# Cross-attention and a routed FFN on one core: two heads a slot, context loaded by channels, up weights issued ahead of down weights

## The chip, the cores and the metric

The kernel is written for Trainium2 and runs on one core. The metric is the device time of the program in microseconds (us). A core has five engines with queues of their own: TensorE (PE; its weight loads are shown apart as PEld), VectorE (DVE), ScalarE (ACT), GpSimd (POOL) and SyncE (SP), which here issues most DMAs. They meet only at semaphores. The matrix products write into PSUM, eight banks of 512 float32 per partition; all else lies in SBUF.

## The reference, cut to what matters

There are 64 batches of 128 tokens with 128 channels, and for each batch a context of 120 keys. All data is float32.

```python
# x (64, 128, 128), ctx (64, 120, 128); 16 heads of depth 8; 8 experts, top 2, inner 938
x = x + xattn(layernorm(x), ctx)
x = x + ffn(layernorm(x))

# xattn
q, k, v = split(xn @ Wq + bq), split(ctx @ Wk + bk), split(ctx @ Wv + bv)
attn = softmax(q k^T / sqrt(8))
out = concat(attn v) @ Wo + bo

# ffn: a shared SwiGLU and, for each token, its two best experts
swiglu(x) = (silu(x @ G^T) * (x @ U^T)) @ D^T
probs = softmax(x @ gate^T); top two, divided by their sum + 1e-8
out = swiglu_shared(x) + sum over the two experts e: weight_e * swiglu_e(x)
```

## The kernel before

**Attention stage.** The 64 batches go in 32 pairs. `pairs_of` writes out the first two and the last two pairs and loops over the rest two at a time; each engine has a function `body(n, ...)` that gives its own order of work, and this order is written by hand. While pair n is in its attention, the same body also runs the shared FFN and the routing of pair n-1 and prepares queries, keys, values and maxima of pair n+1.

For one pair the chain is: x is normalised (`xn`, VectorE), x and the context are transposed on TensorE (`inputsT`, L911) and copied to `xT` (ScalarE), and queries, keys and values are multiplied out (`queries`, `keys_values`). `q_out` (L607, VectorE) writes `q_masked`, in which each of the four heads of a 32-row group is zero outside its own channels. `scores_of` (L932) multiplies queries by keys for the row maxima (`maximum`, VectorE). `max_split` (L342, GpSimd) lays the maxima out in a rounded part and a remainder, `max_transposed` (L942) transposes them and ScalarE copies them to `maxT`. `scores_transposed` (L948) then makes the scores with the keys on the partitions, minus the maxima: four plain products of keys and queries and four rounded (float32r) products of minus ones and maxima, summed in four banks. ScalarE takes their exponentials in two halves per batch (`exps`), `pv` (L958) multiplies by the values, with each head in a slot of 32 rows, of which 9 are used: 8 channels and the sum of the exponentials. The result is copied (`oT`), transposed per batch (`heads_of`), divided by the sums (`normalise`), transposed again (`o_full`) and projected (`project`).

**PSUM.** Four banks hold the scores, three (`ring`) go round among all other steps, one (`b_y`) collects the shared FFN's output. A step that writes a bank must wait for those who read it before.

**Routing.** `router_pick` and `router_rows` (VectorE) find each token's two experts and rows; `rows_out` (L368, GpSimd) stores the token rows with four indirect DMAs per pair. In GpSimd's body it stands ahead of `max_split` for the next pair.

**Routed stage.** 71 tiles of 256 rows, each with one expert. For each tile SP loads the rows, the up weights (949 KB) and the down weights (512 KB). ScalarE and VectorE split the up weights of the next tile into a rounded part (`up_high`) and a remainder (`up_low`), one piece in each of the first four steps of the tile before. TensorE works through eight steps of gate and up products and eight of down products; `rowsT` (L1152) transposes the next tile's rows in step 4. ScalarE's pieces and its silus stand in one queue. On SP, each load waits for its own event: the rows for the additions of three tiles before, the up weights for the split of the tile before (`low_ready`), the down weights for the end of the tile two before (`y_b_done`).

The functions in question and those that call them:

Of the kernel before, what the change touches and what calls it, by code (L numbers as in the profile page):

```python
# [12 lines left out]
P = 128  # L13
# [4 lines left out]
SLOT = 32  # L18
LOW_AT = 16
# [30 lines left out]
def build(nc, t):  # L50
# [3 lines left out]
    with ExitStack() as ctx:  # L54
# [11 lines left out]
        def columns(packed, widths):  # L66
# [27 lines left out]
        ctx_in = [sb(f"ctx_in{n}", [KEYS, 2, D]) for n in range(2)]  # L94
# [6 lines left out]
        xT = sb("xT", [D, 2 * P + 2 * KEYS])  # L101
        q_masked = [sb(f"q_masked{n}", [D, 2, IN_GROUP, P]) for n in range(2)]
        kT = [sb(f"kT{n}", [D, 2 * KEYS]) for n in range(2)]
        v_heads = [sb(f"v_heads{n}", [KEYS, 2, HEADS, SLOT]) for n in range(2)]
# [4 lines left out]
        oT = [sb(f"oT{b}", [P, GROUPS * P]) for b in range(2)]  # L109
# [52 lines left out]
        b_x2, b_router = ring[0], ring[2]  # L162
        b_gate_up = (ring[0], ring[2], ring[1], ring[1], ring[2], ring[1], ring[2], ring[0])
# [10 lines left out]
            "inT_done", "xT_ready", "q_done", "kv_done", "q_ready", "k_ready", "v_ready",  # L174
# [11 lines left out]
            "rows_high_ready", "gate_up_b_done", "silu_b_done", "hidden_b_done", "y_b_done", "weighted_done")}  # L186

# [15 lines left out]
        def _(sp):  # L203
# [3 lines left out]
            def load_ctx(n, p):  # L207
                sp.dma_start(ctx_in[p][:], t["ctx"][bass.ds(n * 2, 2), :, :].rearrange("b p d -> p b d")).then_inc(s[f"ctx_loaded{p}"], 16)
# [98 lines left out]
            for slot in range(IN_LAST):  # L307
                tile_loads(TURNS - 1, slot)
# [113 lines left out]
        def _(act):  # L422
            act.wait_ge(s["consts_loaded"], 16 * N_CONSTS)

            def xT_out(n):
                act.wait_ge(s["inT_done"], n + 1)
                act.activation(xT[:], b_in[:, 0:2 * P + 2 * KEYS], ACT.Copy).then_inc(s["xT_ready"], 1)

            def k_out(n, p):

                act.wait_ge(s["kv_done"], n + 1)
                act.activation(kT[p][:], b_kv[:, 2 * D:2 * D + 2 * KEYS], ACT.Identity, bias=bk).then_inc(s["k_ready"], 1)

            def v_out(n, p):
                act.wait_ge(s["kv_done"], n + 1)
                act.activation(v_heads[p][:, :, :, 0:DEPTH].rearrange("k b h e -> k (b h) e"),
                               b_kv[0:KEYS, 0:2 * D].rearrange("k (h e) -> k h e", e=DEPTH), ACT.Copy).then_inc(s["v_ready"], 1)
# [13 lines left out]
            def oT_out(n, b):  # L451
                act.wait_ge(s["pv_done"], 2 * n + b + 1)
                act.activation(oT[b][:], b_pv[b][:], ACT.Copy).then_inc(s["oT_ready"], 1)
# [42 lines left out]
            def body(n, p, half, number):  # L496
# [93 lines left out]
        def _(dve):  # L590
# [31 lines left out]
            def normalise(n, b):  # L622
                dve.wait_ge(s["heads_done"], 2 * n + b + 1)
                by_head = b_heads[b][:].rearrange("p (h e) -> p h e", e=SLOT)
                dve.reciprocal(inv_sum[:, b, :].unsqueeze(2), by_head[:, :, DEPTH:DEPTH + 1]).then_inc(s["inv_sum_done"], 1)
# [633 lines left out]
```

## Time and profile before

| what | value |
|---|---|
| median of 3 runs | 1439.08 us (1437.07 to 1439.51) |
| the profiled execution | 1439.47 us, span 1437.6 us |
| mean granted clock of TensorE | 0.992 of full speed |
| TensorE busy (products / weight loads) | 95% / 87% |
| VectorE, ScalarE, GpSimd busy | 69%, 59%, 35% |
| HBM traffic | 126.07 MB read, 25.21 MB written |

The span falls into a start of about 27 us, 32 pairs up to about 750 us, and 71 routed tiles from about 766 us to the end. The share of busy time does not say what a stage waits for; that is read from the stage itself. Products are pipelined, so the distance between the starts of two steps says more than the duration of one product.

### The profile page before, as it was taken

To read this page: it belongs to the slowest core of one execution; us is meant where nothing else is said; L and a number is where in the kernel's file an instruction comes from. 1 tells how busy PE (TensorE), PEld (TensorE's weight loads), DVE (VectorE), ACT (ScalarE), POOL (GpSimd) and SP (SyncE) were. 2 spreads that over 40 slices of the span, in tenths; PEclk is the share of its full clock that TensorE was granted. 3 is DMA by queue.
4 is the path that set the end of the run, shared out by engine and by line. 5 is a ranking of instruction groups with operands and counts; after the bars stand their busy time and mean duration, and the time that the engine had idled before them with its cause. 6 is when DMAs were issued, how large, how long until landed. Compare 5 with 4: busy or idle time off the path is not lost.

```text
span 1437.6 us, 42385 instructions
## 1 busy us (share of the span) xinstructions
PE 1368.7 (95%) x14379; PEld 1255.0 (87%) x14379; DVE 995.2 (69%) x2981; ACT 843.6 (59%) x1826; POOL 497.5 (35%) x695
## 2 busy tenths in 40 slices
PE   5799999999999999999988999999999999999997
PEld 3688888888888888888777999999999999999997
DVE  4677777777777777777655666666666666666674
ACT  3576665766657666576554555555555555555553
POOL 1233433334343343433321333333333333333333
PEclk9999999999999999999998999999999999999999
DMA  4210100101101011010044766666667666666763
GB/s 142 38 33 24 37 29 26 31 24 36 29 26 31 24 36 29 26 32 23 22 77 142 196 194 185 183 193 192 186 191 196 195 195 184 185 190 180 194 192 81
DMA packets 97026, 151.77 MB, mean 106 GB/s; under 512 B 9568, under 2 KB 76256, under 8 KB 96992
## 3 DMA queue, kind: packets, MB, share of 16 engines
q1 hardware_dynamic: 72448, 133.48, 30.3%
q0 software_dynamic: 24544, 17.84, 8.0%
q8 instruction: 20, 0.33, 0.1%
q14 instruction: 14, 0.11, 0.0%
HBM read 126.07 MB, written 25.21 MB: 105 GB/s over the span
## 4 chain that ended last, share of the span: by engine, by line
PE 64%; DVE 10%; issue 8%; ACT 6%; DMA 6%; SPq 2%; POOL 1%; DVEq 0%; ACTq 0%; POOLq 0%
PE scores L906 28%; PE ring L906 13%; PE b_y L1028 11%; PE ring L1028 8%; DMA up_raw<-in_up_all 5%; DVE q_masked L610 3%; ACT probsT L448 2%; DVE hiddenT L725 2%; PE ring L945 2%; ACT L533 1%; PE ring L1155 1%; ACT silu L480 1%; DVE row_max L618 1%; PE ring L989 1%; ACT up_high L494 1%
## 5 line engine op out<-in xcount | busy, mean ns | idle before, releaser
L410 POOL DMA_INDIRECT out_rows<-weighted,rows_in x142 | 220.8, 1555 | 455.3 <-DVE weighted L874 413.2
L906 PE MATMUL scores<-x_high,up_high 128*128 128x256 f32 (+1 forms) x1080 | 352.4, 326 | 1.0 <-DVE x_low L862 1.0
L1028 PE MATMUL b_y<-down_tile,hiddenT 128*128 128x128 f32 x1904 | 300.1, 280 | 12.2 <-DVE hiddenT L725 11.2
L906 PE MATMUL scores<-x_high,up_low 128*128 128x256 f32 (+1 forms) x1080 | 303.7, 281 | 0.0
L906 PE MATMUL scores<-x_low,up_high 128*128 128x256 f32 (+1 forms) x1080 | 303.1, 281 | 0.0
L564 ACT ACTIVATE silu<-scores 128x256 f32<-128x256 f32 x497 | 189.4, 381 | 176.5 <-PE scores L906 174.7
L725 DVE TENSOR_TENSOR hiddenT<-scores,silu 128x256 f32<-128x256 f32 x504 | 211.3, 420 | 118.0 <-ACT silu L564 115.4
L1028 PEld LDWEIGHTS b_y<-down_tile,hiddenT 128*128 128x128 f32 x1904 | 252.6, 191 | 36.3 <-DVE hiddenT L725 17.9
L744 DVE TENSOR_TENSOR up_low<-up_raw,up_high 128x476 fp32r<-128x476 f32 (+1 forms) x284 | 183.4, 647 | 74.3 <-ACT up_high L494 72.1
L906 PEld LDWEIGHTS scores<-x_high,up_high 128*128 128x128 f32 (+1 forms) x1080 | 204.4, 189 | 1.4 <-issue 1.4
L906 PEld LDWEIGHTS scores<-x_low,up_high 128*128 128x128 f32 (+1 forms) x1080 | 205.1, 190 | 0.0
L494 ACT ACTIVATE up_high<-up_raw 128x476 fp32r<-128x476 f32 (+1 forms) x284 | 169.0, 596 | 61.2 <-DMA up_raw<-in_up_all 56.4
L906 PEld LDWEIGHTS scores<-x_high,up_low 128*128 128x128 f32 (+1 forms) x1080 | 202.5, 188 | 0.0
L374 POOL DMA_INDIRECT routed_rows<-rows,row_to x128 | 126.9, 992 | 197.4 <-DVE row_to L720 165.3
L618 DVE TENSOR_REDUCE row_max<-scores 128x8 f32<-128x960 f32 x128 | 147.3, 1152 | 32.5 <-PE scores L906 32.3
L1028 PE MATMUL ring<-down_tile,hiddenT 128*128 128x128 f32 x980 | 150.1, 275 | 7.6 <-DVE hiddenT L725 7.2
L906 PE MATMUL ring<-x_high,up_high 128*128 128x256 f32 (+1 forms) x465 | 149.5, 322 | 0.0
L480 ACT ACTIVATE silu<-ring 128x256 f32<-128x256 f32 x217 | 83.2, 383 | 108.5 <-PE ring L906 105.2
L448 ACT ACTIVATE probsT<-scores 120x1024 f32<-120x1024 f32 x128 | 127.2, 1020 | 24.7 <-PE scores L906 23.8
L1028 PEld LDWEIGHTS ring<-down_tile,hiddenT 128*128 128x128 f32 x980 | 129.6, 190 | 10.3 <-DVE hiddenT L725 10.0
L725 DVE TENSOR_TENSOR hiddenT<-ring,silu 128x256 f32<-128x256 f32 x217 | 91.8, 423 | 62.1 <-ACT silu L480 58.1
L906 PE MATMUL ring<-x_low,up_high 128*128 128x256 f32 (+1 forms) x465 | 130.1, 280 | 0.0
(145 smaller groups left out, 2350.6 us busy)
## 6 DMA issues: line engine op xcount, KB each, us to landing
up_raw<-in_up_all SPq DMA_DIRECT2D x72, 949.0 KB, 5.3
down_tile<-in_down_all SPq DMA_DIRECT2D x72, 512.0 KB, 3.3
rows_in<-routed_rows SPq DMA_DIRECT2D x71, 130.0 KB, 2.8
x_in<-in_x SPq DMA_DIRECT2D x32, 128.0 KB, 2.4
out_rows<-out_tile SPq DMA_DIRECT2D x32, 128.0 KB, 1.8
ctx_in<-in_ctx SPq DMA_DIRECT2D x32, 120.0 KB, 2.3
out_rows<-weighted,rows_in POOLq DMA_INDIRECT x142, 4.3
routed_rows<-shape_consts SPq DMA_DIRECT2D x8, 260.0 KB, 6.2
```

The costliest lines, as they stand in the source:

```text
L374: pool.indirect_dma_start(routed[:, :], bass.IndirectOffsetOnAxis(row_to[b][k][:, 0:1], 0), rows[:, b, k, :], None).then_inc(s["scattered" ...
L410: pool.indirect_dma_start(out[:, :], bass.IndirectOffsetOnAxis(rows_in[slot][:, h, AT_TOKEN:].bitcast(I32), 0), weighted[slot % 2][:, h, : ...
L448: act.activation(probsT[b][:, columns_], scores[0:KEYS, columns_], ACT.Exp, scale=DEPTH ** -0.5)\
L480: ins = act.activation(silu[step % 4][:], bank_[:, 0:WIDE], ACT.Silu)
L494: act.activation(up_high[n][:, pieces[piece]], up_raw[n][:, pieces[piece]], ACT.Copy).then_inc(s["high_ready"], 1)
L564: ins = act.activation(silu[step % 4][:], bank_[:, 0:WIDE], ACT.Silu)
L610: dve.scalar_tensor_tensor(q_masked[p][:, b, :, :], b_q[:, b * P:(b + 1) * P].unsqueeze(1).broadcast_to([D, IN_GROUP, P]), bq, head_mask.u ...
L618: dve.tensor_reduce(row_max[b][:, half * 8:(half + 1) * 8].rearrange("p (g j) -> p g j", j=IN_GROUP), banks[:, :, 0:IN_GROUP * KEYS].rearr ...
L725: ins = dve.tensor_tensor(hiddenT[step % 4][:], bank_[:, WIDE:2 * WIDE], silu[step % 4][:], ALU.mult)
L744: dve.tensor_tensor(up_low[n][:, pieces[piece]], up_raw[n][:, pieces[piece]], up_high[n][:, pieces[piece]], ALU.subtract)\
L906: return pe.matmul(o_, l_, r_, start=start, stop=stop)
L1028: last = pe.matmul(to[:, h * D:(h + 1) * D], hidden_[:, h * P:(h + 1) * P], down[:, step * D:(step + 1) * D], start=step == 0 and h == 0, ...
```

## The change

**Two heads a slot.** A slot of 32 columns now carries two heads of 16. The values of a pair of heads lie in three half slots: first head, zeros, second head. The first head's product uses half slots 1 and 2, the second's half slots 2 and 3, and the second is added to the first in the same 32 rows. Both batches of a pair fit one bank (`b_pv`), with one copy to `oT`, four transposes instead of eight (`heads_of`), and one reciprocal and one product for both batches (`normalise`).

**Context by channels.** The context arrives transposed from the host (`ctxT`). `inputs_keys` transposes only x and multiplies the keys out at once; `values` follows behind the queries. `xT` holds x alone. SP's context load waits for the values instead of the transposes.

**The maxima's product first.** In `scores_transposed` the four rounded products of the maxima open the sums, the four plain ones close them.

**Orders.** TensorE's body puts the first half of the first batch's value product ahead of the second batch's transposed scores and the other half behind them; the heads' transposes stand once, behind the first gate and up products. The three ring banks change names. ScalarE copies the keys right behind `xT` and `oT` ahead of the table load. VectorE normalises once and moves the second hidden product in front of the second maximum.

**Up weights ahead.** SP issues the up weights of tile t+1 between the rows and the down weights of tile t.

TensorE, inside the loop over pairs, from the first transposes for the next pair to its values, before (q_masked and kT are queries and keys, maxT the maxima, probsT the exponentials, ring the three shared banks; a line without an operand only waits or counts):

```order
L916 MATMUL ring<-shape_consts,xn 128x128 x2
L918 MATMUL ring<-shape_consts,ctx_in 128x120 x2
L960 REGISTER_ALU
L906 MATMUL ring<-probsT,v_heads 32x128 x8
L960 REGISTER_ALU
L906 MATMUL ring<-probsT,v_heads 32x128 x8
L906 MATMUL scores<-q_masked,kT 120x512 x4
L906 MATMUL scores<-maxT,minus_ones 120x512 x4
L906 MATMUL ring<-xT,small_weights 128x256
L906 MATMUL ring<-xT,small_weights 128x240
L906 MATMUL ring<-small_weights,xT 120x128 x2
L971 MATMUL ring<-shape_consts,oT 128x128 x4
```

The same place now:

```order
L925 MATMUL ring<-shape_consts,xn 128x128 x2
L926 ISA
L916 MATMUL ring<-ctxT,small_weights 128x240
L968 REGISTER_ALU
L972 MATMUL ring<-probsT,v_heads 32x128 x8
L1070 REGISTER_ALU
L916 MATMUL scores<-maxT,minus_ones 120x512 x4
L916 MATMUL scores<-q_masked,kT 120x512 x4
L972 MATMUL ring<-probsT,v_heads 32x128 x8
L916 MATMUL ring<-xT,small_weights 128x256
L916 MATMUL ring<-small_weights,ctxT 120x128 x2
L1012 REGISTER_ALU
```

The key product stands where the context's transposes stood, only eight of the first batch's sixteen value products are left ahead of the second batch's scores, and the first batch's transposes of oT are gone from this place.

VectorE, in the same loop, from behind the router's rows to the last of the second maximum and the second hidden product, before (row_max are the maxima, inv_sum and o belong to the normalisation):

```order
L625 RECIPROCAL inv_sum<-ring 128x16
L627 TENSOR_TENSOR o<-ring,inv_sum 128x128
L618 TENSOR_REDUCE row_max<-scores 128x8
L732 ISA
L725 TENSOR_TENSOR hiddenT<-ring,silu 128x256
L625 RECIPROCAL inv_sum<-ring 128x16
L627 TENSOR_TENSOR o<-ring,inv_sum 128x128
L618 TENSOR_REDUCE row_max<-scores 128x8
L732 REGISTER_ALU
L725 TENSOR_TENSOR hiddenT<-ring,silu 128x256
```

The same place now:

```order
L625 TENSOR_REDUCE row_max<-scores 128x8
L742 ISA
L735 TENSOR_TENSOR hiddenT<-ring,silu 128x256
L633 RECIPROCAL inv_sum<-ring 128x32
L636 TENSOR_TENSOR o<-ring,inv_sum 128x256
L742 REGISTER_ALU
L735 TENSOR_TENSOR hiddenT<-ring,silu 128x256
L625 TENSOR_REDUCE row_max<-scores 128x8
```

The first normalisation is gone, the other one takes both batches, and the second hidden product stands ahead of the second maximum.

SP, at the start of the routed stage, behind the last store of the shared output, before (expert_i is the table that gives a tile's expert):

```order
L255 DMA out_rows<-out_tile 128x2x128
L282 TENSOR_LOAD expert_i
L282 ISA x2
L283 ISA
L283 DMA down_tile<-in_down_all 128x1024
L271 TENSOR_LOAD expert_i
L271 ISA x2
L272 ISA
L272 DMA up_raw<-in_up_all 128x1898
```

The same place now:

```order
L260 DMA out_rows<-out_tile 128x2x128
L276 TENSOR_LOAD expert_i
L276 ISA x2
L277 ISA
L277 DMA up_raw<-in_up_all 128x1898
L287 TENSOR_LOAD expert_i
L287 ISA x2
L288 ISA
L288 DMA down_tile<-in_down_all 128x1024
```

The up weights of tile 2 stand ahead of the down weights of tile 1; from here on, and in the loop behind it, every up load is one tile further on than the down load that follows it.

The diff, cut to its core:

```diff
-        b_in, b_q, b_kv = ring[0], ring[2], ring[0]
-        b_pv, b_heads = (ring[1], ring[2]), (ring[1], ring[1])
-        b_full, b_wo = ring[0], ring[2]
-        b_max = (ring[0], ring[1])
+        b_in_k, b_q, b_v = ring[0], ring[2], ring[0]
+        b_pv, b_heads = ring[1], ring[0]
+        b_full, b_wo = ring[2], ring[1]
+        b_max = (ring[2], ring[0])
...
-                    sp.wait_ge(s["inT_done"], n + 1)
+                    sp.wait_ge(s["v_done"], n + 1)
                     load_ctx(n + 2, p)
...
+            load_up(0, 2)
             load_down(0, 1, True)
             for slot in range(2, UNROLL):
-                load_up(0, slot)
+                load_up((slot + 1) // UNROLL, (slot + 1) % UNROLL)
                 load_down(0, slot)
 
-            def tile_loads(turn, slot):
+            def tile_loads(turn, slot, last=False):
+
                 load_rows(turn, slot)
-                load_up(turn, slot)
+                if not last:
+                    load_up(turn + (slot + 1) // UNROLL, (slot + 1) % UNROLL)
                 load_down(turn, slot)
...
                 exps(n, 0, 1)
                 if not last:
                     xT_out(n + 1)
-                oT_out(n, 0)
+                    k_out(n + 1, 1 - p)
                 exps(n, 1, 0)
                 exps(n, 1, 1)
                 if not last:
-                    k_out(n + 1, 1 - p)
                     v_out(n + 1, 1 - p)
+                oT_out(n)
                 act.activation(table_cue[:], minus_half[:, 0:1], ACT.Silu)
-                oT_out(n, 1)
...
-                normalise(n, 0)
...
                     maximum(n + 1, 0, 0)
                 if not first:
                     hidden_of(n - 1, 0)
-                normalise(n, 1)
+                normalise(n)
+                if not first:
+                    hidden_of(n - 1, 1)
                 if not last:
                     maximum(n + 1, 0, 1)
                 if not first:
-                    hidden_of(n - 1, 1)
                     hidden_of(n - 1, 2)
...
+            def inputs_keys(n, p, half):
 
                 pe.wait_ge(s["xn_done"], n + 1)
+                for b in range(2):
+                    pe.transpose(b_in_k[:, b * P:(b + 1) * P], xn[p][:, b, :], ident)
                 pe.wait_ge(s[f"ctx_loaded{p}"], 16 * (half + 1))
...
+                mm(b_in_k[:, 2 * P:2 * P + 2 * KEYS], wk, ctxT[p][:]).then_inc(s["in_k_done"], 1)
...
                 for g in range(GROUPS):
-                    mm(score_bank[g][0:KEYS, :], kT[p][group_rows(g), b * KEYS:(b + 1) * KEYS],
-                       q_masked[p][group_rows(g), b, :, :].rearrange("e j q -> e (j q)"), stop=False)
+                    mm(score_bank[g][0:KEYS, :], minus_ones[group_rows(g), :], maxT[b][group_rows(g), :], stop=False)
...
+            def pv(n, p, b, half_):
+
+                pe.wait_ge(s["probsT_ready"], 4 * n + 2 * b + half_ + 1)
+                for second in range(2):
+                    for slot_ in range(4):
+                        h = half_ * 8 + slot_ * 2 + second
+                        last = pe.matmul(b_pv[slot_ * SLOT:(slot_ + 1) * SLOT, (2 * b + half_) * P:(2 * b + half_ + 1) * P],
+                                         v_heads[p][:, b, h // 2, second * HALF_SLOT:second * HALF_SLOT + SLOT],
+                                         probsT[b][:, h * P:(h + 1) * P], start=second == 0, stop=second == 1, skip_group_check=True)
...
                 if not last:
-                    inputsT(after, 1 - p, half + p)
-                pv(n, p, 0)
+                    inputs_keys(after, 1 - p, half + p)
+                if not first:
+                    pe.wait_ge(s["raw_logits_out"], n)
+                pv(n, p, 0, 0)
+                pe.wait_ge(s["probsT_ready"], 4 * n + 2)
                 scores_transposed(n, p, 1)
-                if not first:
-                    pe.wait_ge(s["raw_logits_out"], n)
+                pv(n, p, 0, 1)
                 if not last:
                     queries(after)
-                    keys_values(after)
-                heads_of(n, 0)
+                    values(after, 1 - p)
                 if not first:
                     rank(b4, young)
-                if not last:
+                pv(n, p, 1, 0)
+                pv(n, p, 1, 1)
+
+
+                if not last:
+                    scores_of(after, 1 - p, 0)
                     pe.wait_ge(s["q_ready"], 2 * n + 4)
...
+                heads_of(n)
```

## Rows read from the trace of the kernel before

**Rows 1.** Busy time by stage: window, its length, PE, PEld, DVE, ACT, POOL, clock, DMA

```profile
80.00:700.00 620.00, 604.27 (x7570) 516.25 (x7568) 464.63 (x1621) 396.26 (x770) 237.70 (x467) 1.00 0.10 29
765.00:1416.00 651.00, 640.52 (x5497) 636.78 (x5498) 437.09 (x1044) 370.48 (x907) 211.52 (x136) 1.00 0.68 188
```

**Rows 2.** Waits of the window 80 to 700: total us, times, longest

```profile
PEld b_y L1028 <- DVE hiddenT L725: 12.6, 28, 0.5
...
PE ring L906 <- DVE q_masked L610: 5.4, 28, 0.2
```

**Rows 3.** Timeline of one pair, PE: start, duration, line, output and inputs, count

```profile
388.01 1.13 PE L906 MATMUL scores<-q_masked,kT 32*120 32x512 f32 x8
...
390.31 0.38 PE L916 MATMUL ring<-shape_consts,xn 128*128 128x128 f32 x2
390.53 0.37 PE L918 MATMUL ring<-shape_consts,ctx_in 120*128 120x120 f32 x2
...
393.39 1.10 PE L906 MATMUL ring<-xT,small_weights 128*128 128x256 f32 x4
394.33 0.60 PE L906 MATMUL ring<-small_weights,xT 128*120 128x128 f32 x4
...
396.68 1.17 PE L906 MATMUL scores<-kT,q_masked 32*128 32x120 f32 x32
...
403.73 0.66 PE L945 MATMUL ring<-shape_consts,spread 128*128 128x128 f32 x4
...
410.44 1.13 PE L906 MATMUL scores<-q_masked,kT 32*120 32x512 f32 x8
```

**Rows 4.** Timeline of the same pair, TensorE's weight loads; in brackets idle before

```profile
388.54 0.20 PEld L906 LDWEIGHTS scores<-maxT,minus_ones 32*120 32x120 f32 x4 [0.23 <-issue]
...
390.82 0.38 PEld L906 LDWEIGHTS ring<-probsT,v_heads 120*32 120x32 f32 x16 [0.15 <-issue]
391.52 0.38 PEld L906 LDWEIGHTS ring<-probsT,v_heads 120*32 120x32 f32 x16 [0.32 <-ACT probsT L448]
392.09 0.30 PEld L906 LDWEIGHTS scores<-q_masked,kT 32*120 32x120 f32 x8 [0.20 <-issue]
```

**Rows 5.** Timeline of the same pair, ACT: the second batch's exponentials

```profile
393.50 1.94 ACT L448 ACTIVATE probsT<-scores 120x1024 f32<-120x1024 f32 x2 [0.67 <-PE scores L906]
```

**Rows 6.** Timeline, DVE: row_to of this pair, q_masked of the pair after it

```profile
396.24 0.34 DVE L720 CAST row_to<-rows_f 128x1 int32<-128x1 f32 x4
...
416.55 1.41 DVE L610 SCALAR_TENSOR_TENSOR q_masked<-ring,small_weights,shape_consts 128x512 f32<-128x512 f32 x2 [0.45 <-PE ring L906]
```

**Rows 7.** Timeline, POOL of this pair; then POOL and PE of a late pair

```profile
397.45 1.09 POOL L374 DMA_INDIRECT routed_rows<-rows,row_to  x1 [4.56 <-DVE row_to L720]
...
402.32 0.23 POOL L350 CAST spread<-row_max 128x16 fp32r<-128x16 f32 x1
...
696.57 0.22 POOL L350 CAST spread<-row_max 128x16 fp32r<-128x16 f32 x1
...
697.15 0.66 PE L945 MATMUL ring<-shape_consts,spread 128*128 128x128 f32 x4 [1.95 <-POOL spread L352]
```

**Rows 8.** Timeline, PE: row transposes of the second and the last two tiles

```profile
773.92 0.38 PE L1155 MATMUL ring<-shape_consts,rows_in 128*128 128x128 f32 x2
...
1406.76 0.38 PE L1155 MATMUL ring<-shape_consts,rows_in 128*128 128x128 f32 x2
1415.87 0.38 PE L1155 MATMUL ring<-shape_consts,rows_in 128*128 128x128 f32 x2
```

**Rows 9.** Timeline of a late tile, ACT and PE

```profile
1320.25 0.60 ACT L494 ACTIVATE up_high<-up_raw 128x476 fp32r<-128x476 f32 x1 [4.25 <-DMA up_raw<-in_up_all]
...
1321.93 0.71 PE L1028 MATMUL ring<-down_tile,hiddenT 128*128 128x128 f32 x4 [2.89 <-DVE hiddenT L725]
```

**Rows 10.** Timeline of the late tile, SP's issues

```profile
1308.84 0.33 SPq L283 DMA_DIRECT2D down_tile<-in_down_all  x1
...
1315.01 0.33 SPq L272 DMA_DIRECT2D up_raw<-in_up_all  x1
```

More of the change, by code:

```diff
@@ L18 @@
 SLOT = 32
+HALF_SLOT = 16
 LOW_AT = 16
@@ L93, in build @@
         x_in = [sb(f"x_in{n}", [P, 2, D]) for n in range(2)]
-        ctx_in = [sb(f"ctx_in{n}", [KEYS, 2, D]) for n in range(2)]
+        ctxT = [sb(f"ctxT{n}", [D, 2 * KEYS]) for n in range(2)]
         stats1, mv1 = sb("stats1", [P, 2, 6]), sb("mv1", [P, 2, 2])
@@ L108, in build @@
         probsT = [sb(f"probsT{b}", [KEYS, HEADS * P]) for b in range(2)]
-        oT = [sb(f"oT{b}", [P, GROUPS * P]) for b in range(2)]
+        oT = sb("oT", [P, 2 * 2 * P])
         inv_sum = sb("inv_sum", [P, 2, HEADS])
@@ L307, in _ @@
             for slot in range(IN_LAST):
-                tile_loads(TURNS - 1, slot)
+                tile_loads(TURNS - 1, slot, slot == IN_LAST - 1)
             sp.wait_ge(s["out_stored"], 16 * PAIRS + 1)
@@ L449, in exps, with oT_out @@
                    .then_inc(s["probsT_ready"], 1)
[L451 to L453 removed]
+            def oT_out(n):
+                act.wait_ge(s["pv_done"], 2 * n + 2)
+                act.activation(oT[:], b_pv[:], ACT.Copy).then_inc(s["oT_ready"], 1)
             def o_fullT_out(n):
@@ L951, in scores_transposed @@
                 for g in range(GROUPS):
-                    mm(score_bank[g][0:KEYS, :], kT[p][group_rows(g), b * KEYS:(b + 1) * KEYS],
-                       q_masked[p][group_rows(g), b, :, :].rearrange("e j q -> e (j q)"), stop=False)
+                    mm(score_bank[g][0:KEYS, :], minus_ones[group_rows(g), :], maxT[b][group_rows(g), :], stop=False)
                 for g in range(GROUPS):
-                    last = mm(score_bank[g][0:KEYS, :], minus_ones[group_rows(g), :], maxT[b][group_rows(g), :], start=False)
+                    last = mm(score_bank[g][0:KEYS, :], kT[p][group_rows(g), b * KEYS:(b + 1) * KEYS],
+                              q_masked[p][group_rows(g), b, :, :].rearrange("e j q -> e (j q)"), start=False)
@@ L956, in scores_transposed @@
                 last.then_inc(s["scoresT_done"], 1)
-            def pv(n, p, b):
-                for half_ in range(2):
-                    pe.wait_ge(s["probsT_ready"], 4 * n + 2 * b + half_ + 1)
-                    for g in range(2 * half_, 2 * half_ + 2):
-                        for j in range(IN_GROUP):
-                            h = g * IN_GROUP + j
-                            last = mm(b_pv[b][j * SLOT:(j + 1) * SLOT, g * P:(g + 1) * P], v_heads[p][:, b, h, :],
-                                      probsT[b][:, h * P:(h + 1) * P])
-                last.then_inc(s["pv_done"], 1)
@@ L968, in heads_of @@
-            def heads_of(n, b):
-                pe.wait_ge(s["oT_ready"], 2 * n + b + 1)
-                for g in range(GROUPS):
-                    last = pe.transpose(b_heads[b][:, g * P:(g + 1) * P], oT[b][:, g * P:(g + 1) * P], ident)
+            def pv(n, p, b, half_):
[6 more added lines that the diff above has]
+                                         probsT[b][:, h * P:(h + 1) * P], start=second == 0, stop=second == 1, skip_group_check=True)
+                if half_ == 1:
+                    last.then_inc(s["pv_done"], 1)
@@ L972, in heads_of @@
+            def heads_of(n):
+                pe.wait_ge(s["oT_ready"], n + 1)
+                for c in range(4):
+                    last = pe.transpose(b_heads[:, c * P:(c + 1) * P], oT[:, c * P:(c + 1) * P], ident)
                 last.then_inc(s["heads_done"], 1)
             def o_full(n):
-                pe.wait_ge(s["o_ready"], 2 * n + 2)
+                pe.wait_ge(s["o_ready"], n + 1)
                 for b in range(2):
@@ L1086, in body @@
                     down(b4, 0)
-                elif not last:
-                    pe.wait_ge(s["v_ready"], n + 2)
                 o_full(n)
@@ L1122, in _ @@
             pe.wait_ge(s["minus_ones_ready"], 1)
-            inputsT(0, 0, 0)
+            inputs_keys(0, 0, 0)
+            queries(0)
+            values(0, 0)
             pe.wait_ge(s["bo_ready"], 1)
-            queries(0)
-            keys_values(0)
             scores_of(0, 0, 0)
```

72 lines of the change are left out of this document (32 added, 40 removed).

## Prediction

> **What bounds the kernel now.** I read the stages first [rows 1]: in the attention stretch TensorE is busy for 604.27 of 620 us, in the routed stretch for 640.52 of 651. TensorE bounds both, so a gain must come out of its waits or its own work. Next, who it waits for [rows 2]: in 28 pairs of batches its weight loads lost 12.6 us to the hidden values of the shared FFN, 0.45 a pair, and its value products 5.4 us to q_masked, 0.2 a pair. Then one pair in order of time [rows 3]. A pair begins with the transposed scores of its first batch, at 388.01, and the next one at 410.44, so a pair lasts 22.43 us. I write +x for x us behind that start. Last the engines that hand over inside the pair [rows 5 to 7] and, for the routed tiles, the spacing of the row transposes [rows 8], a late tile [rows 9] and the DMA issues around it [rows 10].
>
> **Routed tiles.** 71 tiles run one after the other. The second tile's row transposes start at 773.92, the last one's at 1415.87, and two neighbours without a wait lie 9.11 us apart (1406.76 and 1415.87) [rows 8]. 69 periods of 9.11 are 628.6; the trace has 641.95, so 13.4 us are lost. Where they go shows at the late tile [rows 9]: ScalarE stands 4.25 us before the first high piece until up_raw has landed, the silus behind it in the queue stand with it, and TensorE then waits 2.89 us for the hidden values. In that tile SP issued the down weights at 1308.84 and only behind them and a load of rows, at 1315.01, the up weights, which had landed 5.24 us later [rows 9, 10]. In the new program the up weights of tile t+1 stand behind the rows of tile t and ahead of its down weights. What allows the load (the split of the tile before) comes at about the moment in a tile at which SP issues it today; the tile it fetches is one further on, so the lead grows by a whole period, 9.11 us, twice the worst lateness of 4.25. What is then queued behind the up load's wait is the down load; it still waits for the same event and has the next tile's first two steps as cover. The lost 13.4 us go. Bounds: 11, if some of the short delays have another cause, and 14, if the quiet period shrinks by 0.01.
>
> **Attention pairs, up to the queries.** Two transposes of the context go, together 0.29 with the switch behind them (390.53 to 390.82), 0.15 of it that switch [rows 3, 4]. The key product takes their place: queries and keys take 0.94 for 256 and 240 columns (393.39 to 394.33), so the keys 0.455. The first half of the value product starts at 2.52 + 0.455 + 0.15 = +3.13; the first exponential is over by then, as it was used at +2.81. Half a value product with the switch behind it takes 0.57 (391.52 to 392.09) [rows 4], so the second transposed scores start at +3.70, against +4.08; the second exponential ended at about +3.5 and its 0.32 wait is hidden. The scores take 1.30 (392.09 to 393.39 [rows 3, 4]), which gives +5.00, and the other half of the value product, now behind them, +5.57. There the queries start; before, +5.38. They are 0.19 later.
>
> **Up to the maxima's transposes.** VectorE's q_masked starts 6.11 us into a pair and in every second pair has waited for the queries (0.45) [rows 6], so it slides to +6.30. Behind it on VectorE stand the router's rows, ending with row_to at 396.24; then GpSimd's four indirect stores from 397.45 (+9.44), and only at 402.32 (+14.31) the split of the next pair's maxima [rows 6, 7]. In the one pair where GpSimd was late, TensorE's maxima transposes started 0.58 behind the split's start (696.57 to 697.15) [rows 7]. So before they could have started at +14.89 and did at +15.72 (403.73) [rows 3]: 0.83 of slack. Now the earliest start is 14.89 + 0.19 = +15.08.
> Does TensorE get there in time? The exponentials of the second batch start 1.41 behind its scores (392.09 to 393.50) and take 1.94 [rows 4, 5]: 3.70 + 1.41 + 1.94 = +7.05. TensorE's own work is longer. From 394.33 to the next pair's scores at 396.68 it took 2.35, with the 0.2 wait for q_masked and four transposes of oT in it; two transposes take 0.22 (390.31 to 390.53), so without both 1.71 are left. With 0.485 for the queries that is 5.57 + 0.485 + 1.71 = +7.8, against +8.67. From these scores to the maxima's transposes it took 7.05 (403.73). The 0.45 wait for hidden values leaves this stretch, as the second hidden product moves in front of VectorE's maximum: +14.4. A new wait comes in: both batches are normalised at once, behind the first hidden product, and the transposes of o stand behind that. No row shows its length, but up to 0.7 it changes nothing. I take 0.3. TensorE then arrives before +15.08 and waits for GpSimd: the gain is 15.72 - 15.08 = 0.64 a pair, not the 0.9 that it has saved. What follows (403.73 to 410.44, 6.71) is as before, so a pair lasts 21.79.
> 30 pairs have both the indirect stores and a next pair. In one of them GpSimd is late already and the 0.19 is lost: 29 x 0.64 - 0.19 = 18.4. The first and last pair I put at 0.64 each, 1.3, the prologue at nothing.
>
> **Edits costed at nothing.** The single oT copy, the four transposes of oT that go, the narrower xT and the joined reciprocal and product all take time off engines that GpSimd's split now outlasts; with that cover gone they are part of the 0.9. The context load waits for the value product instead of the transposes, some 4 us later; behind it in SP's queue are the load of x and the store of out, each with more than half a pair to spare. Two heads in one slot keep the count of the value products: 64 passes a pair of the same shape.
> The new order inside the transposed scores the trace does not show. Ahead of the weight loads of the maxima's product stands a gap of 0.23 [rows 4]. If it belongs to the change from plain to rounded products, it may vanish, as a switch lies there anyway, or fall between two products a second time: -0.23 to +0.23 for each of the two per pair. I take 0, because either order streams the same columns.
> The Trainium skill, page TensorEngine Tiling (Array Packing), section Key Properties, says that a change of tiling mode drains TensorE while another tile of the same mode does not. By it the order inside the scores is worth nothing. The 0.23 gap inside one mode speaks against so plain a rule; by the gap the queries could come up to 0.46 earlier and a pair would gain up to its 0.83 of slack and more.
>
> **Sum.** 13.4 + 18.4 + 1.3 = 33.1. The profiled execution took 1439.47 (span 1437.6 and 1.87 around it), 0.4 above the median of 1439.08. 1439.47 - 33.1 = 1406.4, so 1406.
>
> **Rivals.**
> 1. TensorE alone decides, GpSimd does not: q_masked comes earlier, because the scores lose their gaps. For it: the 0.23. Against it: in every second pair VectorE is busy up to q_masked's start without a wait, so only half the pairs can gain more than 0.83. A mean of 0.95 a pair makes 28.5, with 13.4 and 1.3 about 43: 1396.
> 2. The first half of the pair costs more: two more switches than I count, or +0.23 in both scores. The queries are then 0.65 late, and the gain is 0.18 a pair, 5.4: 1439.5 - 5.4 - 13.4 = 1421. With half of it, 1414.
> 3. The change of the load order does not do what it says: the up weights come late for lack of DMA bandwidth, not of lead. Against it: 5.24 for a load in a period of 9.11. Then 1439.5 - 19.7 = 1420.
> 4. Slower: the two heads of one slot write the same rows and columns of the accumulator, and if the second must let the first leave, the four column groups no longer overlap. Place: the 16 passes of each half value product. Price: now 0.57 less a switch of 0.2 for 16, 0.025 each; apart, as the oT-like 128-column transposes of rows 3 stand (0.22 for two, 0.11 each), so 16 x 0.085 = 1.4 a half, 2.7 before the queries. 2.7 - 0.64 is 2.1 a pair, +62, less 13.4: 1488. It decides against the change from about 1.1 us in the two halves ahead of the queries. Against it: a half already loads 16 weights for eight products [rows 4], so the two passes of one head add into the same place, back to back, at the full rate.
>
> **How the numbers follow.** Forecast 1406 with its own range 1400 to 1412: 0.56. Rival 1: 0.14. Rival 2: 0.18. Rival 3: 0.05. Rival 4: 0.05, and 0.02 for nothing gained at all. The range runs from rival 1's 1396 to just over rival 2's 1421: 1396 to 1422. A change below 0.2% (2.9 us) is no change for a measurement of this kernel. Faster 0.92, same 0.02, slower 0.06.
>
> **What would show it.** Right: 9.11 between nearly all row transposes and no wait of the high pieces for up_raw; a pair of about 21.8; TensorE waiting 0.2 to 0.7 at the maxima's transposes with GpSimd's split as releaser; the queries at about +5.6. Wrong: a pair above 22.2 or below 21.4; the queries later than +5.8 (rival 2); value products whose passes stand more than 0.05 apart (rival 4); row transposes still 9.3 and more apart (rival 3).

## The result

The changed kernel takes 1406.2 us (median, 1402.4 to 1406.8), the kernel before, measured beside it, 1439.3: a ratio of 0.9767, with a 95% interval of 0.9746 to 0.9787. The forecast was 1406. That the total was met to the microsecond is luck: several terms of the sum did not come out, and their errors have both signs. The profile shows which.

The profiled execution has a span of 1405.0, against 1437.6. I cut both spans at the same five events: the first pair's transposed scores, the last pair's, and the row transposes of the second and of the last routed tile.

| stretch | before | after | difference |
|---|---|---|---|
| start to the first pair | 27.05 | 27.74 | +0.69 |
| first to last pair (31 spacings) | 699.15 | 677.25 | -21.9 |
| last pair to the second tile | 47.72 | 48.00 | +0.28 |
| second to last tile (69 spacings) | 641.95 | 630.43 | -11.5 |
| last tile to the end | 21.73 | 21.58 | -0.15 |

### The profile page after: what moved, and what is told of

It is laid out like the page before. It is cut to its first block, busy times and chain, and to the rows that moved or that the text cites. A ratio compares the mean times of both kernels' runs of the same rounds, so it can differ in the third digit from the quotient of the medians.

```text
span 1405.0 us, 41934 instructions
## 1 busy us (share of the span) xinstructions
PE 1345.8 (96%) x14187; PEld 1231.6 (88%) x14187; DVE 1015.7 (72%) x2917; ACT 825.7 (59%) x1794; POOL 497.7 (35%) x695
## 4 chain that ended last, share of the span: by engine, by line
PE 69%; POOL 9%; DVE 9%; issue 7%; ACT 3%; DMA 1%; POOLq 1%; DVEq 0%; SPq 0%; ACTq 0%
PE scores L916 31%; PE b_y L1038 14%; PE ring L916 9%; PE ring L1038 9%; POOL routed_rows L382 8%; DVE q_masked L617 3%; PE ring L953 2%; PE ring L972 2%; PE ring L1162 1%; ACT L540 1%; DVE row_to L730 1%; PE ring L999 1%; DVE xn L610 1%; POOL spread L360 1%; POOL spread L358 1%
## 5 line engine op out<-in xcount | busy, mean ns | idle before, releaser
L1038 PE MATMUL b_y<-down_tile,hiddenT 128*128 128x128 f32 x1904 | 295.6, 278 | 4.6 <-DVE hiddenT L735 3.7
L916 PE MATMUL ring<-x_high,up_low 128*128 128x256 f32 (+1 forms) x465 | 130.9, 282 | 0.0
```

The lines of the kernel that those rows point to most:

```text
L916: return pe.matmul(o_, l_, r_, start=start, stop=stop)
L1038: last = pe.matmul(to[:, h * D:(h + 1) * D], hidden_[:, h * P:(h + 1) * P], down[:, step * D:(step + 1) * D], start=step == 0 and h == 0, ...
```

## Profile after

The page's fourth part follows the chain of waits back from the end. Its shares by engine and by line, of the changed kernel:

```profile
PE 69%; POOL 9%; DVE 9%; issue 7%; ACT 3%; DMA 1%; POOLq 1%; DVEq 0%; SPq 0%; ACTq 0%
```

GpSimd holds 9% of that chain. In the kernel before it held 1%, although its split would there have let TensorE start only 0.83 us earlier than it did. A chain names who was last, not who is next; the slack has to be read from the pair.

One normal pair of the changed kernel from the timeline, to be held against [rows 3, 4, 6 and 7]. It starts at 377.11 and the next one at 398.71. Columns: start, duration, engine, line, operation, output and inputs, shape, count; in brackets the idle time before it and its releaser.

```profile
377.11 0.49 PE L916 MATMUL scores<-maxT,minus_ones 32*120 32x512 f32 x4
...
379.60 0.57 PE L916 MATMUL ring<-ctxT,small_weights 128*128 128x240 f32 x2
...
380.11 0.64 PE L972 MATMUL ring<-probsT,v_heads 120*32 120x128 f32 x16
...
380.68 0.49 PE L916 MATMUL scores<-maxT,minus_ones 32*120 32x512 f32 x4
...
381.96 0.64 PE L972 MATMUL ring<-probsT,v_heads 120*32 120x128 f32 x16
...
382.54 0.70 PE L916 MATMUL ring<-xT,small_weights 128*128 128x256 f32 x2
...
383.27 1.41 DVE L617 SCALAR_TENSOR_TENSOR q_masked<-ring,small_weights,shape_consts 128x512 f32<-128x512 f32 x2
...
385.32 0.34 DVE L730 CAST row_to<-rows_f 128x1 int32<-128x1 f32 x4
...
386.53 1.09 POOL L382 DMA_INDIRECT routed_rows<-rows,row_to  x1 [4.57 <-DVE row_to L730]
...
390.45 0.96 POOL L382 DMA_INDIRECT routed_rows<-rows,row_to  x1 [0.30 <-issue]
...
391.42 0.22 POOL L358 CAST spread<-row_max 128x16 fp32r<-128x16 f32 x1
...
391.72 0.23 POOL L360 TENSOR_TENSOR spread<-row_max,spread 128x16 f32<-128x16 f32 x1
...
392.01 0.66 PE L953 MATMUL ring<-shape_consts,spread 128*128 128x128 f32 x4 [0.39 <-POOL spread L360]
...
398.71 0.49 PE L916 MATMUL scores<-maxT,minus_ones 32*120 32x512 f32 x4
```

Read it from the bottom, where the last line is the next pair. TensorE stands 0.39 us at the maxima's transposes, and the releaser is GpSimd's split. The split stands right behind the fourth indirect store, and the first store where it stood before: +9.42 (before +9.44), the split at +14.31 (before +14.31). So GpSimd has not moved within the pair; TensorE has come closer to it. The waits of the stretch from 80 to 680 say the same (engine and line, who was waited for, total us, times, longest):

```profile
POOL routed_rows L382 <- DVE row_to L730: 132.1, 28, 5.0
...
PE ring L953 <- POOL spread L360: 13.3, 28, 3.4
```

28 times, once a pair, TensorE waits for the split; the wait for hidden values of [rows 2] is gone. The spacings of the pairs alternate between 21.54 and 21.60, because the split starts at +14.23 in one pair and at +14.31 in the next.

The routed stretch, TensorE's row transposes of the second and of the last two tiles [rows 8]:

```profile
752.99 0.38 PE L1162 MATMUL ring<-shape_consts,rows_in 128*128 128x128 f32 x2
...
1374.29 0.38 PE L1162 MATMUL ring<-shape_consts,rows_in 128*128 128x128 f32 x2
1383.42 0.38 PE L1162 MATMUL ring<-shape_consts,rows_in 128*128 128x128 f32 x2
```

No spacing of the 69 is above 9.14, and ScalarE's high pieces have no idle time any more [rows 9]; but none is 9.11 either. 630.43 / 69 is 9.137. The busy times of the stretch show TensorE busy in all 630.40 us, so it waits for nobody (window, length, PE, PEld, DVE, ACT, POOL, granted clock, DMA share, GB/s):

```profile
753.00:1383.40 630.40, 630.40 (x5453) 630.40 (x5452) 460.60 (x1036) 372.95 (x898) 211.33 (x136) 1.00 0.68 190
```

What the load order did to the transfers stands in the page's sixth part (KB each, median us from issue to landing):

```profile
up_raw<-in_up_all SPq DMA_DIRECT2D x72, 949.0 KB, 5.0
down_tile<-in_down_all SPq DMA_DIRECT2D x72, 512.0 KB, 9.1
```

The down weights, 3.3 us before, now land 9.1 us behind their issue; the larger load now runs ahead of them, which is how I read it. No engine waits for them in the routed stretch.

## The experiments

All ratios are to the kernel before, measured beside each of them. The edits are cut to their core.

**The load order alone.** The kernel before, with SyncE's part of the change only:

```diff
 def tile_loads(turn, slot, last=False):
     load_rows(turn, slot)
-    load_up(turn, slot)
+    if not last:
+        load_up(turn + (slot + 1) // UNROLL, (slot + 1) % UNROLL)
     load_down(turn, slot)
```

> The kernel before, with only the new order of the loads in SyncE's queue (up weights of the next tile ahead of this tile's down weights). Theory: this half of the change takes the late loads of the routed tiles away and nothing else, and the steady period of 9.137 us that the changed kernel shows instead of 9.11 comes with the new load order: 69 periods of 9.137 are 630.4 against 641.95, so 11.5 less, 1427.8 us. Rival A: the 9.137 comes from the attention half (its buffers lie elsewhere): then the period here is 9.11, and the gain 13.4: 1425.9. Rival B: the loads are late for want of bandwidth: ScalarE still waits for up_raw and the time stays at 1439. In all three the attention pair stays at 22.4.

Measured 1427.9 us, ratio 0.9932 (0.9914 to 0.9950). The last two of its row transposes, and the second tile's:

```profile
776.87 0.38 PE L1158 MATMUL ring<-shape_consts,rows_in 128*128 128x128 f32 x2
...
1396.35 0.38 PE L1158 MATMUL ring<-shape_consts,rows_in 128*128 128x128 f32 x2
1405.46 0.38 PE L1158 MATMUL ring<-shape_consts,rows_in 128*128 128x128 f32 x2
```

The period is 9.11 and the stretch 628.59: 13.36 less. Rival A is right on the period and rival B is out: the load order is worth the forecast's 13.4, and the 9.137 comes in with the attention half. The time of 1427.9 is the theory's 1427.8 by luck, since the theory had the wrong period. That the time fell by only 9.5 to 10 has another place: this profile lost 0.75 ahead of the first pair, 0.6 in the first two pairs and 1.36 in the pair with GpSimd's late store, whose program is unchanged here (the section on the prediction shows that pair).

**The attention half alone.** The changed kernel with the old load order, the reverse of the diff above.

> The changed kernel with the old order of the loads (this tile's up weights, then its down weights). Theory: the attention half alone is worth the 21.9 us that the stretch between the first and the last pair lost, less the 0.9 that the prologue and the way to the second routed tile gained: 21 less than before, 1418 us, with a pair of 21.57, and the late loads are back (13 us lost over the routed tiles). Rival: the halves help each other (the load order also clears SyncE's queue for the pairs): then the pair is above 21.8 here and the time above 1421.

Measured 1412.4 us, ratio 0.9819 (0.9802 to 0.9836). The pair is 21.59, the late loads are back: 53 times ScalarE waited for up_raw, 54.7 us together and up to 4.3, and the routed stretch is 641.77. So the pairs do not need the load order. The time is 5.6 below the expectation; 1.9 of that is the kernel before, 1437.4 beside this one against 1439.3. The profiled execution was the slowest of its four (1416.1 against 1409.5 for the fastest), so its trace cannot hold all of that; 2.2 of it is the stretch ahead of the first pair, 25.51 against 27.74. The halves' gains, 0.68% and 1.81%, add to 2.49% where the whole change brought 2.33%: no sign that one helps the other.

**The split ahead of the fourth store.** On the changed kernel, in GpSimd's order:

```diff
-    rows_out(n - 1)
+    rows_out(n - 1, 0)        # three of the four indirect stores
     max_split(n + 1, 0)
+    rows_out(n - 1, 1)        # the fourth
     norm2(n)
```

> The changed kernel, with GpSimd's split of the next pair's maxima moved ahead of the fourth indirect store; the store follows it. Theory: in a pair of the changed kernel TensorE has arrived at the first maxima's transposes at +14.5 and waits 0.39 for the split (0.57 its weight load); the split could start at +13.04, right behind the third store, so TensorE goes on without waiting. 29 pairs of 0.39 to 0.57: 11.3 to 16.5 less than 1406.2, so 1390 to 1395, a pair of 21.0 to 21.2. GpSimd's second norm starts when it does now, since the same work stands ahead of it. Rival: TensorE is itself the limit by now, and the wait moves to the transposes of x2 or to the next scores: a pair of 21.5 to 21.6 and 1403 to 1407.

Measured 1390.7 us, ratio 0.9674 (0.9655 to 0.9693), better than both kernels. A pair takes 21.14. GpSimd and TensorE in the pair that starts at 366.95, and the chain's shares of this kernel:

```profile
380.00 0.22 POOL L358 CAST spread<-row_max 128x16 fp32r<-128x16 f32 x1
...
380.68 1.00 POOL L384 DMA_INDIRECT routed_rows<-rows,row_to  x1 [0.15 <-issue]
...
381.38 0.66 PE L958 MATMUL ring<-shape_consts,spread 128*128 128x128 f32 x4
```

```profile
PE 94%; DVE 2%; issue 1%; ACT 1%; DMA 1%; POOL 1%; SPq 0%; POOLq 0%; DVEq 0%
```

The split starts at +13.05, TensorE arrives at +14.43 and does not wait. In the chain GpSimd falls from 9% to 1% and TensorE takes 94%. The theory holds: the gain left on the table was 0.44 a pair, between the two readings of the wait, 0.39 and 0.57.

**A longer way to the split.** The opposite: one more sum on GpSimd between the fourth store and the split, so that the chain is longer by a known piece.

```diff
+    pool.tensor_tensor(spare[:], bo_all[:].unsqueeze(1).broadcast_to([P, 2, D]),
+                       bo_all[:].unsqueeze(1).broadcast_to([P, 2, D]), ALU.add)
     max_split(n + 1, 0)
```

> The changed kernel with one more GpSimd sum of 128 x 256 elements, into a tile that nobody reads, between the fourth indirect store and the split of the maxima; it adds work and changes no value. Such a sum takes 0.74 us. Theory: GpSimd's chain (row_to, four stores, split) sets the pair, so each of 29 pairs grows by the whole 0.74 or a little more with its issue: 1406.2 + 21.5 to 24 = 1428 to 1430, a pair of 22.3. Rival: TensorE sets the pair and only the tail of the wait was its own: less than 0.4 a pair, below 1418.

Measured 1421.9 us, ratio 0.9893 (0.9876 to 0.9909); a pair takes 22.11 to 22.17. The expectation's size was off: the sum took 0.62, not 0.74. It starts where the split stood (+14.32), and the split follows 0.56 behind its start, shortly ahead of its listed end, so the split moved from +14.31 to +14.88. The pair moved by the same 0.57. The slope is one to one, which rules out that only the tail of the wait was GpSimd's own.

**The hidden product behind the maximum again**, on the changed kernel and on the one with the early split:

```diff
     normalise(n)
-    hidden_of(n - 1, 1)
     maximum(n + 1, 0, 1)
+    hidden_of(n - 1, 1)
```

> The changed kernel, with the second hidden product on VectorE behind the second maximum again, as in the kernel before. The product then ends at about +12.9 instead of +11.7, and the second down product, which starts at +12.35, about 0.55 later. Theory: TensorE arrives at the maxima's transposes 0.55 later, where it has waited 0.39 for GpSimd's split; so only 0.16 a pair shows, 29 x 0.16 = 4.6: 1411 us. Rival A: what TensorE loses there shows in full: +16, 1422. Rival B: the maximum that then ends 0.4 earlier gives it back: 1406.

> The kernel with the early split, with the second hidden product on VectorE behind the second maximum, as in the kernel before. Theory: without the wait for GpSimd as cover the 0.55 of the late hidden product shows in full: 29 x 0.55 = 16 more than 1390.7, 1406 to 1407, a pair of 21.7. Rival: the same small step as with the cover, 4 to 5 us: 1395.

Measured 1407.9 us, ratio 0.9790 (0.9773 to 0.9807), on the changed kernel, and 1404.7 us, ratio 0.9771 (0.9754 to 0.9787), with the early split. In both the pair is 21.65: it grew by 0.08 (from the mean of 21.54 and 21.60) where GpSimd's split was the cover, and by 0.51 where it was not. The wait of the first of the two, in the pair that starts at 374.51:

```profile
387.27 0.71 PE L1037 MATMUL b_y<-down_tile,hiddenT 128*128 128x128 f32 x4 [0.24 <-DVE hiddenT L735]
```

TensorE then reaches the maxima's transposes at +14.95 and goes straight on, in either kernel. So this edit of the change brought almost nothing within the change, and is worth 14 us as soon as the split is early. The theory was right in kind; the 0.16 expected under the cover was 0.08.

**The old order inside the transposed scores**, on the kernel with the early split, where nothing covers it:

```diff
-    mm(score_bank[g][0:KEYS, :], minus_ones[group_rows(g), :], maxT[b][group_rows(g), :], stop=False)
+    mm(score_bank[g][0:KEYS, :], kT[p][...], q_masked[p][...], stop=False)
 for g in range(GROUPS):
-    last = mm(score_bank[g][0:KEYS, :], kT[p][...], q_masked[p][...], start=False)
+    last = mm(score_bank[g][0:KEYS, :], minus_ones[group_rows(g), :], maxT[b][group_rows(g), :], start=False)
```

> The kernel with the early split, with the old order inside the transposed scores: the four products of queries and keys open the sum, the four of the maxima close it. Here TensorE waits for nobody for long, so what the order costs shows in full. Theory (the rule that a change of mode costs and another tile of the same mode does not, and the prediction's 0): the same time, 1390 to 1391.5, the second transposed scores 1.28 as now. Rival: the gap of 0.23 ahead of the maxima's weight loads comes back in both scores of a pair: 2 x 0.23 x 31 = 14, 1405. Between the two, the queries reach VectorE later by what the second scores lose.

Measured 1390.4 us, ratio 0.9676 (0.9660 to 0.9692), against 0.9674; the pair is 21.16 instead of 21.14. The second scores of a pair in this kernel:

```profile
371.06 1.13 PE L921 MATMUL scores<-q_masked,kT 32*120 32x512 f32 x8
...
371.59 0.20 PEld L921 LDWEIGHTS scores<-maxT,minus_ones 32*120 32x120 f32 x4 [0.23 <-issue]
371.62 0.81 PE L921 MATMUL scores<-maxT,minus_ones 32*120 32x512 f32 x4
```

The gap of 0.23 is back on the weight loads, and the pair has lost 0.02. So the gap is hardly lost time; that the weight loads stand there while the products ahead of them still stream is how I read it. By the Trainium skill, page TensorEngine Tiling (Array Packing), section Key Properties, a change of tiling mode drains TensorE and a change of tile alone does not; both kinds of product here use tiles of one shape (32x120), and the 0.02 agrees with that.

**Where the 9.137 comes from.** The change made several tiles of the attention smaller, so everything declared behind them lies elsewhere in memory. The first of three kernels, all with the early split, puts unused tiles of the lost size back:

```diff
+        pads = [sb("pad0", [P, 32])]               # behind ctxT
+        pads.append(sb("pad1", [P, 2 * KEYS]))     # behind xT
+        pads.append(sb("pad2", [P, 512]))          # behind v_heads
+        pads.append(sb("pad3", [P, 512]))          # behind oT
```

> The kernel with the early split (1390.7 us), with four unused tiles of 128, 960, 2048 and 2048 bytes a partition put in where the change made context, xT, value and oT tiles smaller, so that the tiles declared behind them lie where they lay in the kernel before. Question: the quiet routed period is 9.137 in every kernel with the attention half and 9.11 in the two without it. Theory: the place of the tiles in memory does it, so the period is 9.11 here: 69 x 0.027 = 1.9 less in the routed stretch (628.6 against 630.4), 1389 us. Rival: it is something else of the attention half (an order of waits, a bank), and the period stays at 9.137, 1390.7.

Measured 1388.2 us, ratio 0.9657 (0.9641 to 0.9673), the lowest median of this study. Its last two row transposes:

```profile
1358.27 0.38 PE L1171 MATMUL ring<-shape_consts,rows_in 128*128 128x128 f32 x2
1367.38 0.38 PE L1171 MATMUL ring<-shape_consts,rows_in 128*128 128x128 f32 x2
```

The period is 9.11 and the stretch 628.59, to the hundredth that of the load order alone. In time the 1.8 us are within the intervals; the trace separates the two. Two more kernels, each run once, ask which tiles:

```diff
+        pad = sb("pad", [P, 1296])      # first kernel: ahead of hiddenT_rest
+        pad = sb("pad", [P, 656])       # second kernel: ahead of x_high
```

> The kernel with the early split, with one unused tile of 5184 bytes a partition ahead of hiddenT_rest: the inputs' halves, the silus and the four full hidden tiles stay where the changed kernel has them, hiddenT_rest, the rows and the weighted tiles go back to where they lay in the kernel before. With all of them back the routed period was 9.11. In the changed kernel's period the 0.02 come in at the down product of hiddenT_rest. Theory: that product reads a tile at a worse place, so the period is 9.11 here. Rival: it is the place of the tiles in front of it, and the period stays at 9.137.

> The kernel with the early split, with one unused tile of 2624 bytes a partition (41 x 64, about half of the 5184 = 81 x 64 of the whole shift) ahead of the inputs' halves, so that all tiles of the routed stretch that lie behind it move, to places that neither kernel had. Theory: one place is as good as another unless tiles meet, so the period is one of the two seen, 9.11 more likely than 9.137. Rival: the period depends on the place step by step and takes a third value, 9.12 to 9.20.

With the pad ahead of hiddenT_rest the period is 9.14 in every tile (630.66 for the stretch), with the half pad ahead of x_high it is 9.11 (628.59):

```profile
1356.20 0.38 PE L1168 MATMUL ring<-shape_consts,rows_in 128*128 128x128 f32 x2
1365.31 0.38 PE L1168 MATMUL ring<-shape_consts,rows_in 128*128 128x128 f32 x2
```

So the period is 9.11 or, within 0.003, 9.137, and with hiddenT_rest, the rows and the weighted tiles back in their place the loss stays. The theory of the first of the two, that the down product of hiddenT_rest reads a tile at a worse place, is wrong. Of the tiles that moved, x_high, x_low, the silus and the full hidden tiles are left.

Where in a tile the time goes can be read by laying the kernel with the four pads (first two lines) beside the one without them (last two):

```profile
1349.16 0.38 PE L1171 MATMUL ring<-shape_consts,rows_in 128*128 128x128 f32 x2
...
1354.34 0.61 PE L1047 MATMUL ring<-down_tile,hiddenT_rest 128*128 128x128 f32 x4
...
1347.92 0.38 PE L1167 MATMUL ring<-shape_consts,rows_in 128*128 128x128 f32 x2
...
1353.14 0.61 PE L1043 MATMUL ring<-down_tile,hiddenT_rest 128*128 128x128 f32 x4
```

In this tile the first product with hiddenT_rest starts 5.18 behind the row transposes with the pads and 5.22 without, so the loss lies ahead of it, among products that do not read hiddenT_rest. In the tile before, it starts at 5.20 in both, and the loss comes behind it. It belongs to no single product; what meets there stays open.

## Why the prediction came out

**Routed tiles, 13.4 forecast, 11.5 measured.** The mechanism, the lead of a whole period, is right: no wait for up_raw is left, and the load order alone brought 13.36. The step that failed is the quiet period taken as 9.11 from the kernel before. It became 9.137, 69 x 0.027 = 1.9, by the place of tiles that the other half of the change moved. The bound of 11 held it.

**The pair up to the queries, +5.57 forecast, +5.43 measured.** The two halves of the value product took the 0.57 of [rows 4] (380.11 to 380.68, 381.96 to 382.54), the scores 1.28 for the 1.30. The mis-sized term is the key product with the switch behind it: 0.605 in the forecast, 0.51 in the trace (379.60 to 380.11).

**The slide of 0.19.** This is the step that missed. q_masked came 0.05 later (+6.16), and row_to no later at all (+8.21, before +8.23). The first step of the router behind q_masked, row_of, started 1.38 behind it before and 1.33 behind it now. It also reads TensorE's ranking products, which ended 0.03 ahead of it before and end 0.82 ahead of it now, so before it may have waited for them and not for q_masked; no run separates the two. I carried a delay through a queue one to one without a row that showed the queue to be tight. The maxima's transposes so start at +14.83 and +14.90, not +15.08, and a normal pair gains its whole slack, 0.84 instead of 0.64 (28 normal pairs together 23.5).

**Who binds.** That TensorE would wait for GpSimd's split there, 0.2 to 0.7, is shown three ways: by the releaser (0.39), by the longer chain (0.57 for 0.57) and by the early split (the wait gone). TensorE's own arrival, +14.7 in the forecast (14.4 and a new wait of 0.3), is +14.43 in the kernel with the early split, and the new wait, for o, is 0.20.

**The pairs that lost.** The pair with GpSimd's late store was put at 0.19 worse and is 1.47 longer (25.94 against 24.47). The timeline of that pair in the changed kernel, GpSimd's second store and TensorE's maxima transposes:

```profile
671.32 0.97 POOL L382 DMA_INDIRECT routed_rows<-rows,row_to  x1 [3.35 <-issue]
...
675.42 0.90 PE L953 MATMUL ring<-shape_consts,spread 128*128 128x128 f32 x3 [3.40 <-POOL spread L360]
```

The same pair by windows, up to these transposes and behind them (columns as above; the granted clock is the third number from the end):

```profile
657.51:675.42 17.91, 14.50 (x212) 11.27 (x212) 12.69 (x49) 9.77 (x19) 6.13 (x10) 0.99 0.06 19
675.42:683.45 8.03, 8.03 (x57) 8.01 (x57) 3.78 (x9) 3.87 (x9) 2.58 (x9) 0.80 0.02 6
```

The second of these windows in the kernel with the load order alone:

```profile
698.68:706.80 8.12, 8.12 (x57) 8.10 (x58) 3.79 (x9) 3.87 (x9) 2.57 (x9) 0.79 0.02 6
```

And in the kernel before:

```profile
697.15:703.86 6.71, 6.71 (x58) 6.64 (x58) 3.88 (x9) 3.87 (x9) 2.72 (x9) 1.00 0.02 7
```

Up to the maxima's transposes that pair took about as long as before (17.91 against 17.76). What follows took 8.03 instead of 6.71, with the same work, at a granted clock of 0.80 instead of 1.00. The same happened with the load order alone, where the attention is the old one, so the new attention is not needed for it.

The first two pairs were put at a gain of 0.64 each and took 0.12 more in sum. Their windows, before and in the changed kernel, show a lower granted clock now, 0.79 instead of 0.93:

```profile
27.05:74.10 47.05, 38.26 (x459) 29.05 (x458) 31.17 (x90) 29.02 (x53) 13.22 (x30) 0.93 0.20 41
27.74:74.91 47.17, 39.88 (x448) 29.31 (x447) 30.77 (x86) 27.59 (x51) 13.18 (x30) 0.79 0.17 41
```

Five kernels with the early split have the same attention but for unused tiles and the order inside the scores; in three of them the two pairs take 44.9 to 45.0 at a clock of 0.85, in the other two 46.4 at 0.79 and 0.82. So the clock, a term that the forecast did not have, is the likely place of the missing gain or a part of it; no run sets it apart. The stretch ahead of the first pair lies between 25.1 and 27.8 over the kernels of this study, in no order that follows the edits.

**The sum.** The pairs gave 21.9 from the first to the last where 19.0 was forecast. The way from the last pair to the second tile lost 0.28 where a gain of 0.64 was forecast, the tiles gave 1.9 less than forecast, the prologue 0.7 less. So the 1406 holds by errors of both signs, the largest of them 5.6 us in the normal pairs (28 times 0.20).

**The rivals.** Rival 1, TensorE alone, does not describe this kernel; it fits the one with the early split, which at 1390.7 lies 5 below the rival's 1396, and there by another way than an earlier q_masked. Rival 2 would have needed the queries behind +5.8. Rival 3 needed waits for up_raw. Rival 4 needed value products dearer by 0.085 a pass; the half of sixteen passes with its switch still takes 0.57, so two heads that add into the same place do not hold each other up. The order inside the scores was put at 0 and is 0.02 a pair. The hidden product in front of the maximum was to disappear under the wait for GpSimd, and nearly does: 0.08 of 0.51.

## What to carry to other kernels

Where a change takes time from the bounding engine, look for the releaser with the least slack behind it: here 0.83 us of slack capped a saving of 1.29, and one store moved behind the split gave back the rest. An edit that measures almost nothing may be covered, so it is worth timing again once the cover is gone. A delay should be carried through a queue only as far as rows show the queue to be tight.

## What the runs showed of the hardware

The granted clock fell behind single waits of TensorE, and not every time. In the late pair of the twelve kernels (the two given and the ten of the experiments), waits of 1.45 to 1.95 us at the maxima's transposes were followed by a clock of 1.00 six times and of 0.79 once, one of 2.00 by 0.79, and waits of 2.68, 3.20, 3.40 and 3.77 by 0.68, 0.81, 0.80 and 0.79. Of the two levels, 2.4 and 1.2 GHz, a mean of 0.80 holds both. In the changed kernel the fall made 6.71 us into 8.03.

The place of tiles in memory changed a stretch in which TensorE never waits by 0.3% (9.137 against 9.11 a tile), with the same instructions in the same order, as the kernels with the early split with and without the four pads show.

An indirect store holds GpSimd for 0.96 with 0.30 ahead of it, so the stores of a pair start 1.26 apart. An ordinary operation queued behind a store starts sooner: the split 0.97 behind the start of the fourth store (390.45, 391.42).
